# A three-stage transformer block: the closing's scatters, the experts' first pair, the attention's opening

## What was changed

Five edits in one kernel:

1. In POOL's closing one scatter of sequence 6, instead of three, stands ahead of the power of the last half; the other three follow it.
2. The first pair's rows, in both phases, come in two loads, three rows of each partition (EARLY = 3) and then two, with a semaphore each. PE transposes the three into `b4` and the two into `b5`. DVE copies `b4`, ACT copies `b5`, and `up` waits for both copies. The other seven pairs are as before.
3. DVE waits for the attention's weights and scales them (and resets two tables of the routing) ahead of the first experts instead of behind them.
4. POOL's `rope(0, 1)` waits until the first bend on DVE is done.
5. The `warm(6)` ahead of the first `turn_qk` becomes `warm(11)`.

```diff
@@ SP, experts
-                sp.dma_start(rows[:, 0], slots_p[phase][0]).then_inc(rows_in, 16)
+                sp.dma_start(rows[:, 0, 0:EARLY], slots_p[phase][0][:, 0:EARLY]).then_inc(early_in, 16)
+                sp.dma_start(rows[:, 0, EARLY:], slots_p[phase][0][:, EARLY:]).then_inc(rows_in, 16)
@@ PE, turn_in
+                    n = EARLY if isinstance(p, int) and p == 0 else 4
                     for c in range(PC):
                         pe.wait_ge(e_xn, g * PC + (c + 1))
-                        last = turn(b4[:, P * c:P * (c + 1)] if c < 4 else b5[:, 0:P], en[:, c, :], ident)
+                        last = turn(b4[:, P * c:P * (c + 1)] if c < n else b5[:, P * (c - n):P * (c - n + 1)], en[:, c, :], ident)
+                        if n == EARLY and c == n - 1:
+                            last.then_inc(e_early, 1)
                     last.then_inc(e_turned, 1)
@@ PE, up
                         pe.wait_ge(e_xT, g + 1)
+                        if isinstance(p, int) and p == 0:
+                            pe.wait_ge(e_early_xT, phase + 1)
@@ PE, opening
-                warm(6)
+                warm(11)
                 turn_qk(0, 0, 0, -1, 4)
@@ ACT, experts, ahead of its loop
+                act.wait_ge(e_turned, g0 + 1)
+                wait(act, e_hid, g0 * (2 * FC))
+                nc.scalar.copy(enT[:, EARLY:, :].rearrange("p c q -> p (c q)"), b5[:, 0:P * (PC - EARLY)]).then_inc(e_xT, 1)
@@ DVE, norm
-                    dve.wait_ge(rows_in, (g + 1) * 16)
+                    first_pair = isinstance(p, int) and p == 0
+                    if first_pair:
+                        dve.wait_ge(early_in, (phase + 1) * 16)
+                    else:
+                        dve.wait_ge(rows_in, (g + 1) * 16)
                     wait(dve, e_turned, g)
                     for c in range(PC):
+                        if first_pair and c == EARLY:
+                            dve.wait_ge(rows_in, (g + 1) * 16)
@@ DVE, copy_in
+                    if isinstance(p, int) and p == 0:
+                        dve.wait_ge(e_early, phase + 1)
+                        wait(dve, e_hid, g * (2 * FC))
+                        v.tensor_copy(enT[:, 0:EARLY, :].rearrange("p c q -> p (c q)"), b4[:, 0:P * EARLY]).then_inc(e_early_xT, 1)
+                        return
@@ DVE, between the stages
-            experts(0)
             dve.wait_ge(weights_in, 16 * N_WEIGHTS)
             v.tensor_scalar(wqkv[:, 0:D], wqkv[:, 0:D], SCALE, None, ALU.mult)
             v.tensor_scalar(hs4[:], ...).then_inc(weights_scaled, 1)
             dve.wait_ge(weights_scaled, 1)
             fresh_ranks()
+            experts(0)
@@ POOL, opening
                 rstds(1, aveps, arstd, a_var, a_rstd)
+                pool.wait_ge(a_bent, 1)
                 rope(0, 1)
@@ POOL, closing
                 rstds_of_half(0)
-                scatter(LAST - 1, (B - 2) % PAYS, 1, (0, 1, 2))
+                scatter(LAST - 1, (B - 2) % PAYS, 1, (0,))
                 rstds_of_half(1)
-                scatter(LAST - 1, (B - 2) % PAYS, 1, (3,))
+                scatter(LAST - 1, (B - 2) % PAYS, 1, (1, 2, 3))
```

More of the change, by code:

```diff
@@ L36 @@
 PC = 2 * CAP // P
+EARLY = 3
 FC = FF // P
@@ L284, in macaron @@
         rows_in = sem("rows_in")
+        early_in = sem("early_in")
         w1_in = [sem("w1a_in"), sem("w1b_in")]
@@ L314, in macaron @@
         e_xT = sem("e_xT")
+        e_early = sem("e_early")
+        e_early_xT = sem("e_early_xT")
         e_hid = sem("e_hid")
```

## The program it belongs to

```
x = x + 0.5 * ffn(layernorm(x))      # 16 experts, each token goes to the one with the largest logit
x = x + attn(layernorm(x))           # 8 heads of 16, window of 128 keys and 4 sink keys, rotary positions
x = x + 0.5 * ffn(layernorm(x))      # the same experts and the same weights again
```

## Baseline

| | us |
|---|---|
| median of 3 executions | 532.63 (531.9 to 535.16) |
| the profiled execution | 535.43 |
| its span, first to last instruction | 533.6 |
| PE busy | 446.6 (84%) |
| DVE busy | 283.4 (53%) |
| ACT busy | 249.3 (47%) |
| POOL busy | 223.7 (42%) |

### Profiler output for the unedited kernel

The page is one execution under the profiler, slowest core; times in us unless marked ns, Lnnn a source line. Parts: engine busy times, 40 slices in busy tenths (PEclk is TensorE's granted clock), DMA queues, the critical chain, the costliest instruction groups (busy, mean ns, idle before and its releaser), DMA issues.

```text
span 533.6 us, 11602 instructions
## 1 busy us (share of the span) xinstructions
PE 446.6 (84%) x3532; PEld 298.6 (56%) x3537; DVE 283.4 (53%) x1526; ACT 249.3 (47%) x563; POOL 223.7 (42%) x289
## 2 busy tenths in 40 slices
PE   2556079999967789999999999999989679999990
PEld 1445047666643455667566666666655337666660
DVE  3775323333422667676968786878584532333321
ACT  3444123443430456575666666565656405344330
POOL 5576600553463455060544444441214510355464
PEclk9999999999998899999999999999999889999996
DMA  8824124555541360000001010000010124554520
GB/s 276 248 94 168 40 79 139 162 153 156 154 138 57 99 225 2 2 22 2 21 12 33 11 33 13 17 26 28 17 32 18 47 60 125 151 160 140 173 77 25
DMA packets 46499, 45.85 MB, mean 86 GB/s; under 512 B 6859, under 2 KB 35684, under 8 KB 46416
## 3 DMA queue, kind: packets, MB, share of 16 engines
q1 hardware_dynamic: 41840, 37.00, 22.6%
q0 software_dynamic: 4608, 8.22, 4.6%
HBM read 29.49 MB, written 19.17 MB: 91 GB/s over the span
## 4 chain that ended last, share of the span: by engine, by line
PE 44%; DVE 7%; issue 4%; ACT 3%; POOL 2%; another core or an unknown queue 1%; DMA 1%; POOLq 0%; DVEq 0%; ACTq 0%
PE sc L720 9%; PE sc L606 6%; PE b L784 4%; DVE junk L1339 4%; PE b L616 3%; PE sc L712 3%; PE sc L727 3%; PE b L595 2%; PE b L765 2%; PE b L794 2%; ACT probs L1045 2%; PE sc L537 1%; PE b L685 1%; PE b L560 1%
## 5 line engine op out<-in xcount | busy, mean ns | idle before, releaser
L1339 DVE CUSTOM_DVE_ANT_0 junk<-sc,cht 128x256 bf16<-128x256 f32 (+1 forms) x256 | 84.7, 387 | 40.9 <-PE sc L720 39.4
L980 ACT ACTIVATE hT<-sc 128x320 f32<-128x320 f32 x128 | 55.9, 437 | 51.1 <-PE sc L606 34.9
L1546 POOL DMA_INDIRECT slots<-pay,slot_i x64 | 63.6, 994 | 38.3 <-issue 16.2
L606 PE MATMUL sc<-enT,w1s 128*128 128x320 f32 x256 | 74.8, 436 | 0.7 <-issue 0.4
L616 PE MATMUL b<-hT,w2s 128*128 128x320 f32 x256 | 73.8, 432 | 0.0
L1045 ACT ACTIVATE probs<-sc 128x1024 f32<-128x1024 f32 x48 | 49.3, 1026 | 44.2 <-PE sc L727 44.0
L720 PE MATMUL sc<-qkT 32*128 32x256 f32 (+1 forms) x512 | 65.8, 374 | 0.0
L727 PE MATMUL sc<-qnT,qkT 32*128 32x256 f32 x448 | 65.6, 404 | 0.0
L1566 POOL DMA_INDIRECT x<-yrow,ytok x40 | 38.9, 972 | 58.8 <-DVE yrow L1308 48.2
L1566 POOL DMA_INDIRECT out<-yrow,ytok x40 | 38.9, 972 | 58.7 <-DVE yrow L1308 49.0
L606 PEld LDWEIGHTS sc<-enT,w1s 128*128 128x128 f32 x256 | 47.5, 190 | 21.4 <-issue 3.4
(11 more groups left out here) (147 smaller groups left out, 778.1 us busy)
## 6 DMA issues: line engine op xcount, KB each, us to landing
w1s<-in_L_ffn_w SPq DMA_DIRECT2D x32, 256.0 KB
w2s<-in_L_ffn_w SPq DMA_DIRECT2D x32, 256.0 KB
slots<-fresh SPq DMA_DIRECT2D x16, 330.0 KB, 5.5
rows<-slots SPq DMA_DIRECT2D x16, 330.0 KB
xall<-in_L_attn_x SPq DMA_DIRECT2D x8, 256.0 KB
xall<-x SPq DMA_DIRECT2D x8, 256.0 KB, 2.9
out<-xall SPq DMA_DIRECT2D x8, 256.0 KB
slots<-pay,slot_i POOLq DMA_INDIRECT x64
```

The lines of the kernel that those rows point to most:

```text
L606: mm(hid[f], w1s[a][:, P * f:P * (f + 1)], enT[:, :, HALF * a:HALF * (a + 1)], start=True, stop=True).then_inc(e_hid, 1)
L980: nc.scalar.activation(hT[a][:, f, :], hid[f], ACT.Gelu_apprx_tanh).then_inc(e_gelu, 1)
L1339: ins = v.tensor_tensor_reduce(junk[:, head, lo:], sc[h][:, jj, 2 * P * g + lo:2 * P * (g + 1)], table[:, lo:], scale=1.0, scalar=MASKED, ...
L1546: gp.indirect_dma_start(out=slots_d[phase], out_offset=bass.IndirectOffsetOnAxis(ap=slot_i[s][:, t:t + 1], axis=0), in_=pay[s][:, t, :], i ...
```

## Measured

Change in run time: -1.2%.

The changed kernel took 527.02 us (median of 4 runs, 526.07 to 528.41), the kernel before 533.28 beside it: a ratio of 0.988 with a 95% interval of 0.984 to 0.992. That is 6.3 us less, where 5.1 were forecast. Two later measurements on other chips gave 0.988 (0.983 to 0.992) and 0.990 (0.987 to 0.993). The profiled execution of after took 526.96, with a span of 525.2.

What follows compares the result with a forecast made beforehand. PE is busy nearly throughout the loops, so time moves only at hand-overs between stages, chiefly POOL's closing. Terms 3.6 + 0.7 + 0.2 + 0.6 = 5.1 us bring the median from 532.63 to 527.5 us, range 526 to 529.

Steps and rivals of the forecast that it cites:

- Closing: POOL's closing: the last half's power starts two scatters earlier and PE's clock stays up; 3.6 us, from 2.55 to 4.1.
- The queue's part: In POOL's closing: the power begins at 417.76 instead of 420.31, with one scatter ahead; 2.55 us.
- The clock's 0.99: In the closing: PE's idle stretch shrinks from 3.60 to 1.05 us, so gate product to ranks takes 0.99 us less.
- the prediction's limit: POOL's queue in the closing: last half's first scatter at 425.10 at the earliest, wanted at 425.6; gain ends at 4.1 us.
- Second head: Head of the second experts: with two loads and two banks the first product begins 0.7 us sooner, from -0.2 to 1.1.
- First head: Head of the first experts: same edit, but PE is slow up to the first product; 0.2 us, from 0 to 0.7.
- Opening: Attention's opening: the bend without the rope beside it lets `turn_qk` start 0.6 us sooner, from -0.4 to 0.7.
- Weights: Weights ahead of the first experts: DVE's four small instructions are hidden in either place; 0 us, at most 0.4.
- A: Rival, closing: the clock falls although the idle stretch is short, so 0.99 us is not won; 528.5 us, chance 18%.
- B: Rival, heads and opening: they give nothing and 3.6 us alone is left; 529.0 us, chance 13%.
- C: Rival, closing: DVE holds POOL, or POOL waits for it, at every scatter; slower, 534.9 us, chance 4%.
- D: Rival, closing: DVE or ACT is late at the half, so the edit misses its end; 531.1 us, chance 5%.

## Looking back

### Why the prediction was right, term by term

The time came out at 527.02 against 527.5, within the forecast's own range. That the two lie 0.5 apart is in part luck: the gain was 1.2 larger than forecast, but the kernel before stood at 533.28 beside it, not at 532.63. The relative gain was a little larger than 0.96% in all three measurements (1.2, 1.2 and 1.0%). By its median the result lies just beyond the 1% which the prediction gave 0.35, with an interval that reaches back over it. The mechanism was the forecast one. All four terms came out larger than forecast, three of them by 0.2 to 0.3 and the first head's by 0.4; only there the reasoning failed.

**Closing, forecast 3.6.** Over the profiles with the order of before and no added warm matmuls there (16.20, 16.10, 16.15, 16.12, and 17.10 and 17.05 where the clock stayed low longer) the mean is 16.45; with the power moved (12.29 four times, 12.31, 13.98) it is 12.58: 3.87. The queue's part came out at the 2.55 forecast. The clock's 0.99 measured 1.3, since the transposes and the gate's product gain too: from the transposes to the ranks it is 426.62 - 421.98 = 4.64 before and 428.10 - 424.82 = 3.28 at the full clock. POOL's queue, the prediction's limit, came closer than it looked but did not end last. It lets the last scatter start at 418.70 + 6 x 1.28 = 426.38, 9.66 behind the first; it came at 9.89. The places of the last half were complete at 422.19, and the scatter of them began 0.80 later, as it did in all fourteen profiles, with either order and at either clock. POOL was free at 422.49, and a scatter that waits for nothing follows in 0.30, so the queue had 0.2 us in hand, where the prediction had 0.5. More than that 0.2 the order of this queue can hardly give, which no run here tried. One sign of being wrong, scatters more than 1.4 us apart, did come, with 1.47 ahead of 422.99 (and 1.99 around the power itself); by that 0.80 it is DVE's places that were late there, and no held scatter.

**Second head, forecast 0.7.** 4.76 in the mean of seven profiles with two loads, 5.70 in the seven without: 0.94. The transposes came as foretold, now in 0.91 and not 1.26, as DVE is ahead of them. The step that was mis-sized is the last one: the three warm matmuls were put last, up to 4.88 behind the load, and the product behind them. They followed the transposes at 430.74, and the product began 0.11 behind the end of ACT's copy (431.31), 4.76 behind the load.

**First head, forecast 0.2.** Between 4.85 and 5.70 with two loads, mean 5.18 of seven; 5.71 to 5.87 without, mean 5.79: 0.6. It was taken as certain that PE is slow there, from the one profile of before. Whether PE has its full pitch by then differs between executions of the same kernel (warm matmuls in 0.81 and 1.45), so this term is anything from 0.1 to 0.9. This is the term whose reasoning failed: one profile's pitch was taken for a property of the place.

**Opening, forecast 0.6.** In its stretch 0.8 (4.90 to 4.10), and PE bound by the warm matmuls as foretold. The power beside the second bend held next to nothing: that bend takes 1.20 beside the whole of it, where 1.13 was read without. One of its five instructions, `dscaled`, shows it: first beside the rope in the kernel before, then beside the power in the changed kernel.

```profile
179.91 0.99 POOL L426 TENSOR_TENSOR roped<-qkv,cft 128x384 f32<-128x384 f32 x1
...
180.09 0.85 DVE L1374 TENSOR_TENSOR dscaled<-dsum,hs 128x16 f32<-128x16 f32 x1
```

```profile
181.76 1.03 POOL L1561 TENSOR_TENSOR arstd<-aveps,nhalf 128x4 f32<-128x4 f32 x1
...
182.13 0.17 DVE L1399 TENSOR_TENSOR dscaled<-dsum,hs 128x16 f32<-128x16 f32 x1
```

The Trainium skill's page SBUF — State Buffer, section "SBUF: two separate sides", has whichever starts first of a GpSimd instruction that reads SBUF, the memory of these tiles, and a VectorE one with two inputs there keep the shared ports for its whole instruction. The rope's products bear that out: `dscaled` ends at 180.94, right behind `roped` at 180.90, and the bend of 2.44 us beside them takes 1.14 without. The power does not, with `dscaled`, from two inputs, in 0.17 right in its middle.

The prediction named another length of the loop as a sign against it. In the first pair of profiles that sign was there, 29.24 against 28.00. The experiments show falls of the clock there without the edit as well: with both edits the entry took 29.24 to 29.27 in five profiles, without the rope's wait 27.95 to 32.36 in seven, mean 29.4, and with the wait but six warm matmuls 28.00 and 30.88. On average no loss by the edit is seen there. Why the five agree so closely is not settled, and so it isn't shown that the edit has no part in their fall. The times agree with a small term, though they do not show it: alone 0.9986, and left out 0.9898 against 0.9897, neither to be told from none, and 0.8 us is 0.15%.

**Weights, forecast 0.** Measured 1.0012, with 1 in the interval.

The measured sizes add up to 3.87 + 0.94 + 0.6 + 0.8 + 0 = 6.2 us, beside 6.3, 6.1 and 5.7 by the differences of medians on the three chips. The four edits alone give 0.64 + 0.16 + 0.14 - 0.12 = 0.82%, less than the 1.0 to 1.2 of all, but each has an interval of 0.3% to either side, so whether they help each other is open.

**The rivals.** A, the clock falls in the closing anyway: one profile of six, so a mean cost of 0.3 us and not the usual case. B, heads and opening give nothing: fell, by the stretches; the times alone do not tell. What the heads gain is not lost behind them in the profiles: from the first experts' first product to the copy of the first query block it is 101.65 in the mean of the seven with two loads and 101.69 in the seven without, and the second experts' loop is 81.5 and 82.4. C, scatters held by DVE: fell; the four scatters of 416.36 to 420.25, beside DVE's steps for the places, took 1.03 and 0.97 at pitches of 1.27 to 1.34. The same section of the Trainium skill's page SBUF — State Buffer gives 620 ns alone and 3100 beside a VectorE copy in its fast mode. The trace does not agree: no such step up shows in these scatters. D, the edit does not reach the end: fell, by 16.45 to 12.58 and the 0.6% without it.

No version tried beats the changed kernel by more than its measurement is uncertain. Six warm matmuls in place of eleven took 0.5 us out of the opening, and the two medians differ by 1.4 with intervals that overlap.

### What to carry to other kernels

A small operation on the chain that stands in a queue behind long ones of no hurry is worth their whole time, one to one, until the queue itself would end last; count that point from the pitch of the queue before moving more. Where an idle stretch of TensorE shrinks with it, add what its work behind that stretch takes at the low clock, by rows of the same work at either level. Take each clock-bound term from several profiles, because one shows only one of the outcomes; compare stretches between fixed instructions, since spans carry 2 us of other stretches' scatter.

### What the runs showed of the hardware

- The granted clock fell behind idle stretches of the same length in one execution and not in another: behind 1.06 us ahead of the closing's half in one profile of six (1.06 to 1.07 in the others). At the attention's entry it fell in ten of all fourteen profiles, with a cost between 1.2 and 4.4 us against the 27.95 to 28.00 of the four that it spared. What decides between them is open.
- The attention's entry took 29.24 to 29.27 in all five profiles with both of the opening's edits, on three chips, where the other nine lie between 27.95 and 32.36: a fall that comes now and then in one kernel came each time with these edits.
- The last half's first scatter begins 0.80 us behind DVE's last step for it in all fourteen profiles; scatters that follow each other without a wait begin 0.30 behind the end of the one ahead.
- The rope on POOL slows DVE's bend from 1.14 to 2.44 us; the power on POOL, 1.03 long, goes with 1.20, so slows it by some 0.06.
